# Two products in place of three for the first chunk of a feed-forward layer's second product

## What was changed

Chunk 0 uses 73 of 128 rows. The low half of its 64 hidden rows and a copy of their high half are stacked into one operand, multiplied by the high weights held twice (`w2_twice`). The choice rows stand twice in the high operand, at rows 0 to 17, against the high and the low half of b2 in `w2_lo`, beside the low weights of path 0. Two products a block of 128 tokens then replace three. The choice is built 18 wide from VectorE on, transposed, stored and loaded at that width; ScalarE makes the high copy, VectorE's low subtraction is issued for chunk 0 on 64 rows and for chunk 1 on its own, and ScalarE prepares the weights once.

```diff
-    oh_d = nc.dram_tensor("oh_scratch", (2, NP, TT), F16, kind="Internal").ap()
+    oh_d = nc.dram_tensor("oh_scratch", (2, 2 * NP, TT), F16, kind="Internal").ap()
...
+        w2_twice = sb("w2_twice", [P, D], F16)
...
-        oh = sb("oh", [P, SUB, NP], F16)
-        oh_t = sb("oh_t", [NP, TT], F16)
+        oh = sb("oh", [P, SUB, 2, NP], F16)
+        oh_t = sb("oh_t", [2 * NP, TT], F16)
...
+                load(w2_v[NP:2 * NP, 0, :], b2, w2_in)
...
-                    sp.dma_start(m[0:NP, 0, :], there).then_inc(mask_in[g % 2], 16)
+                    sp.dma_start(m[0:2 * NP, 0, :], there).then_inc(mask_in[g % 2], 16)
...
-                        v.tensor_tensor(oh[:, :, :], r_pr[:, :, :], r_top[:, :].unsqueeze(2).to_broadcast([P, SUB, NP]),
+                        v.tensor_tensor(oh[:, :, :, :], r_pr[:, :, :].unsqueeze(2).to_broadcast([P, SUB, 2, NP]),
+                                        r_top[:, :].unsqueeze(2).unsqueeze(3).to_broadcast([P, SUB, 2, NP]),
                                         ALU.is_equal).then_inc(oh_done, 1)
...
                     if c == 0:
+                        if g >= 1:
+                            dve.wait_ge(pair_done, g)
...
                 def masked_low(t, i):
                     c, n = GROUPS[i]
                     dve.wait_ge(hhi_done, groups_before(ph, t) + i + 1)
+                    if c == 0:
+                        v.tensor_tensor(chunk(hlo, t, 0)[0:DM, :], masked_chunk(t, 0)[DM:P, :], chunk(hhi, t, 0)[DM:P, :],
+                                        ALU.subtract)
+                        c, n = 1, n - 1
                     v.tensor_tensor(chunk(hlo, t, c, n), masked_chunk(t, c, n), chunk(hhi, t, c, n), ALU.subtract)\
                         .then_inc(hlo_done, 1)
...
-                    a.activation(oh_t[:, :], ps_oh[0:NP, 0:TT], ACT.Copy, scale=1.0 / WS).then_inc(ohT_done, 1)
+                    a.activation(oh_t[:, :], ps_oh[0:2 * NP, 0:TT], ACT.Copy, scale=1.0 / WS).then_inc(ohT_done, 1)
+
+                def pair_weights():
+
+                    act.wait_ge(w2_ready, 1)
+                    a.activation(w2_twice[0:DM, :], w2_hi[DM:P, 0, :], ACT.Copy)
+                    a.activation(w2_twice[DM:P, :], w2_hi[DM:P, 0, :], ACT.Copy)
+                    a.activation(w2_lo[0:NP, 0, :], w2_hi[0:NP, 0, :], ACT.Copy).then_inc(w2_paired, 1)
...
                     a.activation(chunk(hhi, t, c, n), masked_chunk(t, c, n), ACT.Copy).then_inc(hhi_done, 1)
+                    if i == 0:
+                        a.activation(chunk(hlo, t, 0)[DM:P, :], masked_chunk(t, 0)[DM:P, :], ACT.Copy).then_inc(pair_done, 1)
...
+                def paired_product(dst, high, pair, u, start):
+
+                    t_.matmul(dst, cols(pair, u * P, P), w2_twice[:, :], start=start, stop=False, skip_group_check=True)
+                    return t_.matmul(dst, cols(high, u * P, P), w2_lo[:, 0, :], start=False, stop=False,
+                                     skip_group_check=True)
...
+                    if c == 0:
+                        pe.wait_ge(pair_done, g + 1)
...
+                        elif c == 0:
+                            ins = paired_product(dst, high, low, u, u % 2 == 0)
```

More of the change, by code:

```diff
@@ L211, in macaron @@
         hm_done, hhi_done, hlo_done = sem("hm_done"), sem("hhi_done"), sem("hlo_done")
+        pair_done, w2_paired = sem("pair_done"), sem("w2_paired")
         o_psum, y_done, sq_done, r_eps, r_rstd = (sem("o_psum"), sem("y_done"), sem("sq_done"), sem("r_eps"),
@@ L233, in macaron @@
         block = ctx.enter_context(nc.Block())
-        W1_LOADS, W2_LOADS, ATTENTION_LOADS = 10, 5, 8
+        W1_LOADS, W2_LOADS, ATTENTION_LOADS = 10, 6, 8
         POOL_CONSTS = NP + 6
@@ L471, in spread @@
                     sp.wait_ge(oh_stored, 16 * (g + 1))
-                    sp.dma_start(m[DM:P, :, :], there[0::2, :].unsqueeze(0).to_broadcast([DM, HC, TT]))\
+                    sp.dma_start(m[DM:P, :, :], there[0:NP:2, :].unsqueeze(0).to_broadcast([DM, HC, TT]))\
                         .then_inc(mask_in[g % 2], 16)
-                    sp.dma_start(m[0:DM, 1:, :], there[1::2, :].unsqueeze(0).to_broadcast([DM, HC - 1, TT]))\
+                    sp.dma_start(m[0:DM, 1:, :], there[1:NP:2, :].unsqueeze(0).to_broadcast([DM, HC - 1, TT]))\
                         .then_inc(mask_in[g % 2], 16)
-                    sp.dma_start(m[0:NP, 0, :], there).then_inc(mask_in[g % 2], 16)
+                    sp.dma_start(m[0:2 * NP, 0, :], there).then_inc(mask_in[g % 2], 16)
                 def store(t):
@@ L1525, in ffn @@
                 one_hot(1)
+                if ph == 0:
+                    pair_weights()
                 masked_high(0, 0)
@@ L1861, in choice @@
                     for u in range(SUB):
-                        ins = t_.transpose(ps_oh[0:NP, u * P:(u + 1) * P], oh[:, u, :], ident16[:, :])
+                        ins = t_.transpose(ps_oh[0:2 * NP, u * P:(u + 1) * P],
+                                            oh[:, u, :, :].rearrange("p r e -> p (r e)"), ident16[:, :])
                     ins.then_inc(ohT_psum, 1)
+                def paired_product(dst, high, pair, u, start):
+                    t_.matmul(dst, cols(pair, u * P, P), w2_twice[:, :], start=start, stop=False, skip_group_check=True)
+                    return t_.matmul(dst, cols(high, u * P, P), w2_lo[:, 0, :], start=False, stop=False,
+                                     skip_group_check=True)
                 def path(t, c):
@@ L1886, in path @@
                                                        (w2_hi[:, c, :], w2_lo[:, c, :]))],
-                                                c == 0 and u % 2 == 0, c == LAST, skip=True)
+                                                False, c == LAST, skip=True)
                     if c == HC - 1:
@@ L1894, in turn @@
                         pe.wait_ge(w2_ready, 1)
+                        pe.wait_ge(w2_paired, 1)
                     if choose:
```

## The computation

```python
x = x + 0.5 * ffn(layernorm(x))      # x: (2, 4096, 256)
x = x + attention(layernorm(x))
x = x + 0.5 * ffn(layernorm(x))      # the same weights

def ffn(x):                           # 9 paths, DM = 64
    x_mixed = mix_kernel[0]*x[s-1] + mix_kernel[1]*x[s] + mix_kernel[2]*x[s+1]
    h = einsum('bsd,pdm->bspm', x_mixed, W1) + b1
    stacked = einsum('bspm,pmd->bspd', h, W2) + b2
    scores = tanh(x_mixed @ Wo1 + bo1) @ Wo2 + bo2
    weights = one_hot(argmax(scores), 9)
    collapsed = einsum('bspd,bsp->bsd', stacked, weights)
    return layernorm_affine(x + collapsed, gamma, beta)
```

## The kernel as it stood

| What | Value |
|---|---|
| median of three runs | 1434.1 us |
| profiled execution, its own time | 1429.62 us |
| its span in the trace | 1427.8 us |
| granted TensorE clock, mean | 0.985 |
| TensorE (PE) busy | 1330.3 us, 93% |
| VectorE (DVE) busy | 1150.4 us, 81% |
| ScalarE (ACT) busy | 923.0 us, 65% |
| GpSimd (POOL) busy | 314.5 us, 22% |
| chain that ended last | PE 72%, DVE 14%, ACT 6%, issue 4% |

### Its profile

One profiled execution on the slowest core, in us unless ns is written; L12 is line 12 of the kernel. 1 busy time (PEld: TensorE's weight loads), 2 busy tenths in 40 slices (PEclk: granted clock), 3 DMA queues, 4 the chain that ended last, 5 costly groups with the idle time before them and its releaser, 6 DMA issues.

```text
span 1427.8 us, 24659 instructions
## 1 busy us (share of the span) xinstructions
PE 1330.3 (93%) x7700; PEld 769.9 (54%) x7700; DVE 1150.4 (81%) x2295; ACT 923.0 (65%) x1717; POOL 314.5 (22%) x390
## 2 busy tenths in 40 slices
PE   4899999989999999998989999999998869999996
PEld 2577766754445454544444445454544336767764
DVE  7789999887778787778876778787878777888875
ACT  6676776465666766665865666766666876776741
POOL 2254454360101000310030101000310003444433
PEclk8999999999999999999999999999999999999998
DMA  6165554440010000102010010000102212555544
GB/s 178 35 157 141 138 153 123 123 119 0 31 45 16 29 30 0 46 0 90 30 45 1 30 45 16 29 30 1 45 1 91 72 36 60 144 137 140 128 107 118
DMA packets 91449, 98.43 MB, mean 69 GB/s; under 512 B 9035, under 2 KB 87380, under 8 KB 91348
## 3 DMA queue, kind: packets, MB, share of 16 engines
q1 hardware_dynamic: 86884, 80.91, 19.0%
q0 software_dynamic: 4464, 16.25, 6.0%
HBM read 55.43 MB, written 25.46 MB: 57 GB/s over the span
## 4 chain that ended last, share of the span: by engine, by line
PE 72%; DVE 14%; ACT 6%; issue 4%; DMA 0%; DVEq 0%; POOL 0%; ACTq 0%; SPq 0%; POOLq 0%
PE PS L1756 64%; PE PS L1882 3%; DVE R L1164 2%; DVE R L1158 2%; PE PS L1764 2%; DVE run_max L1152 2%; PE PS L1853 2%; ACT R L1596 2%; ACT R L1600 1%; DVE x_st L878 1%; ACT R L1555 1%; DVE R L849 1%; DVE R L959 1%; PE PS L1862 1%; DVE st L783 1%
## 5 line engine op out<-in xcount | busy, mean ns | idle before, releaser
L1756 PE MATMUL PS<-R 128*128 128x512 f16 (+3 forms) x3456 | 722.4, 364 | 37.0 <-DVE R L1164 27.6
L1756 PEld LDWEIGHTS PS<-R 128*128 128x128 f16 (+1 forms) x3456 | 327.5, 98 | 398.6 <-DVE R L1164 54.2
L1164 DVE TENSOR_TENSOR R<-R 128x512 f16<-128x512 f32 (+3 forms) x288 | 188.9, 656 | 99.4 <-ACT R L1600 97.6
L1587 ACT ACTIVATE R<-PS 128x512 f32 (+5 forms) x288 | 160.1, 557 | 160.5 <-PE PS L1756 160.4
L1596 ACT ACTIVATE R<-R 128x512 f32<-128x512 f32 (+4 forms) x288 | 169.6, 589 | 57.3 <-DVE R L1158 56.5
L1756 PE MATMUL PS<-R,w_hi 128*128 128x512 f16 x636 | 193.1, 386 | 9.4 <-DVE R L833 8.6
L1152 DVE TENSOR_TENSOR run_max<-run_max,R 128x512 f32<-128x512 f32 (+3 forms) x272 | 182.7, 672 | 8.4 <-DVE run_max L1152 1.7
L1756 PE MATMUL PS<-w_hi,R 128*128 128x256 f16 x1024 | 187.7, 273 | 1.5 <-DVE R L913 1.5
L1600 ACT ACTIVATE R<-R 128x512 f16<-128x512 f32 (+3 forms) x288 | 171.1, 594 | 26.7 <-ACT R L1596 0.4
L1158 DVE TENSOR_TENSOR R<-R,max_row 128x512 f32<-128x512 f32 (+4 forms) x288 | 187.0, 649 | 0.5 <-ACT max_row L1664 0.5
L1756 PE MATMUL PS<-w_lo,R 128*128 128x256 f16 x512 | 139.6, 273 | 0.0
(11 more groups left out here) (129 smaller groups left out, 1687.9 us busy)
## 6 DMA issues: line engine op xcount, KB each, us to landing
R<-x_scratch SPq DMA_DIRECT2D x48, 512.0 KB, 4.3
x_scratch<-R SPq DMA_DIRECT2D x32, 512.0 KB, 3.1
R<-R POOLq DMA_DIRECT2D x31, 512.0 KB, 4.6
R<-oh_scratch SPq DMA_DIRECT2D x32, 320.0 KB
R<-in_L_attn_x SPq DMA_DIRECT2D x16, 512.0 KB, 5.2
R<-oh_scratch SPq DMA_DIRECT2D x32, 256.0 KB
out<-R SPq DMA_DIRECT2D x16, 512.0 KB, 3.1
R<-in_L_ffn_W SPq DMA_DIRECT2D x2, 288.0 KB
```

The costliest lines, as they stand in the source:

```text
L1164: v.tensor_tensor(p_lo[:, i * TT + lo:(i + 1) * TT], pf[:, (i % 2) * TT + lo:(i % 2 + 1) * TT], p_hi[:, i * TT + lo:(i + 1) * TT], ALU.sub ...
L1587: a.activation(cols(ring, ring_m + i * TT + lo, TT - lo), ps_s[:, i, lo:], ACT.Abs, scale=1.0 / (QS * XS * D ** 0.5)).then_inc(abs_done, 1)
L1756: ins = t_.matmul(dst, w, xx, start=start and n == 0, stop=stop and n == last, skip_group_check=skip)
```

## Forecast, written ahead of the run

TensorE was taken to set the time in both feed-forward stages, VectorE as next limit; 14.0 - 2.2 - 0.9 - 0.3 = 10.6 us saved, 1434.1 - 10.6 = 1423.5 us, range 1419.5 to 1429.

## Measured

The kernel needs nearly the same time, 0.46% less.

The changed kernel takes 1426.95 us (median of eight runs, 1422.65 to 1432.96) against 1434.17 us for the kernel before in the same series: a ratio of 0.9954, 95% interval 0.9938 to 0.9970. The profiled execution of the changed kernel took 1431.81 us (span 1430.0), one of its longer ones; that of before had taken 1429.62 us, shorter than the runs of before. So the two traces are compared by stretch and not by their ends.

What follows compares the result with a forecast made beforehand.

Steps and rivals of the forecast that it cites:

- The products' saving: TensorE, first chunk, both feed-forward stages: four of twelve products fewer make 0.44 us a tile, over 32 tiles 14.0 us.
- The price of the added instructions: Per tile: ScalarE copy about 0.6 us; VectorE's second subtraction about 0.1 us more, 36 choice columns under 0.05 us.
- The second subtraction: VectorE, per tile: 1.22 us for 1024 columns becomes two of 512 at 0.68 us each, about 0.1 us more.
- ScalarE's copy: Per tile, a copy of 64 x 512, about 0.6 us, on an engine busy 27.5 to 29 of 40 us.
- a turn of 15.1 us still holds VectorE's 14.2 to 14.5 us of work: VectorE, the next limit, waits only 1.09 us in a turn; its work was said to fit the shorter turn.
- the 2.2 us given up: About five tiles where VectorE also takes sums of stored tiles and TensorE is at 38.95 of 40 us: no saving.
- those columns: VectorE, per tile: 36 more choice columns, claimed to add under 0.05 us.
- The slower way that was named: Second subtraction's whole 0.68 us on VectorE's path every turn, VectorE setting the turns: 1441.9 us; slower given chance 0.03.
- 10.6 us of gain: Whole kernel: 14.0 saved, less 2.2 in about five tiles, 0.9 in first and last tiles, 0.3 at the start.
- the forecast's split between the stages: Saving counted over 32 tiles of both feed-forward stages, except about five with sums of stored tiles; first and last tiles cost 0.9 us.

## Afterwards

### Why the prediction was right in direction and too large

**The products' saving: right.** The forecast was that eight products of 256 columns in place of twelve give back 0.44 us a tile at the full clock. In the second stage every full turn went from 15.55 to 15.11 us, and with the third product put back, all else as changed, it was 15.55 again. That stage and its tail gained 5.2 + 0.9 = 6.1 us outside its first turns.

**The price of the added instructions: nearly right by their durations.** The second subtraction was thought to add 0.1 us; 0.69 + 0.69 in place of 1.22 us is 0.16, though with the gaps around it VectorE's path became 0.29 us longer. ScalarE's copy took 0.63 us against 0.6, and no wait of TensorE was put down to it.

**The step that failed: that a turn of 15.1 us still holds VectorE's 14.2 to 14.5 us of work.** It was a sum of busy times; it took the instructions' durations as fixed and left out GpSimd, for which VectorE's work has to wait. In the first stage the turn became 15.88 us, longer than the 15.55 of before, and its last twelve turns, for which about 3 us of saving were counted (12 x 0.44, less the 2.2 us given up), cost 1.5 us more instead.

**The main cause of the outcome** is that the second stage turned the removed products into time and the first stage did not, because there VectorE's subtraction for the mixed x, unchanged in the code, grew from 1.22 to 1.98 us: it now begins while GpSimd's addition of beta (2.35 us over 128 x 1024) is running, and ends 1.09 us behind that addition. The turn is then a loop without TensorE: VectorE's `result` (the second product added to the layer's input), ScalarE's squares of it, GpSimd's root (one over the root of the variance) and addition, VectorE's subtraction and the rest of its turn: 8.22 + 1.09 + 6.57 = 15.88 us. With the third product put back alone the first stage's turn stayed at 15.88 us. With GpSimd's addition cut to one column it fell to 15.11. With the choice 9 wide again and the paired products kept, the addition began 0.72 us earlier, the subtraction took 1.27 us, the turn 15.17, and the kernel 1422.35 us against 1429.06 for the changed kernel in the same series.

**What lengthened the loop: the doubled choice and the split subtraction, not the faster TensorE.** Before, the same sum is 7.51 + 1.09 + 6.28 = 14.88 us (an estimate, with the 1.09 us measured in the changed kernel), so the loop had 0.67 us to spare in a turn of 15.55. The choice written twice (72 columns in place of 36, 0.23 in place of 0.22 us on VectorE) made GpSimd's root take 2.27 in place of 1.55 us, and the split subtraction made the rest of VectorE's turn 6.57 in place of 6.28 us. In the kernel before with the doubled choice alone the root took 2.26 us and VectorE's cycle 15.58 to 15.60 us; the time stayed (1433.77 against 1431.84 us, ratio 1.0009, interval 0.9995 to 1.0022), because VectorE fell behind TensorE by only 0.04 us a turn, and its `result` had ended 0.35 us before TensorE needed it; eight turns just used that up. The forecast priced those columns as "under 0.05 us" of VectorE and left GpSimd out of the sum altogether.

**What the faster TensorE did** was to lengthen the subtraction, not the turn. VectorE used to wait 1.09 us for TensorE right ahead of it, and waits 0.35 us in the changed kernel. Of these 0.74 us the saved products account for 0.44: with the third product put back the subtraction begins 7.77 us behind `result`, not 7.33, and ends at the same 9.31. The other 0.29 is a lead that VectorE lost: its `result` used to end 0.35 us before TensorE needed it, and now TensorE stands waiting and starts 0.05 us behind it.

**The slower way that was named did not come about as told.** It had the second subtraction's whole 0.68 us on VectorE's path in every turn of both stages, and VectorE setting the turns. VectorE did come to set the turns, but in the first stage alone, and the second subtraction put 0.29 us on its path there. The 0.76 us that came on top were in the subtraction for the mixed x; in the second stage that one took 1.37 us and VectorE still waited for TensorE.

**The clock was not in the forecast.** In four profiles with two products for the first chunk the third turn of the first stage took 17.84 to 17.98 us, in three with three products 15.62 to 15.63, at a granted clock that had fallen to 0.50 between 50 and 54 us in the four (0.93 before the change, 0.78 and 0.86 in the other two with three products): about 2.3 us. At the start of the second stage the same turn took 15.22 to 19.4 us from profile to profile, in kernels of both kinds. TensorE's wait just before does not decide it: it was 3.22 us before the change, and 3.52 us both in the changed kernel and with the third product put back. Why the first stage's fall follows the number of products was not tried.

**The sum.** Forecast were 10.6 us of gain, measured 7.2 (4.3 to 8.9 by the interval), and 2.8 by the medians when the same two kernels ran again (ratio 0.9970, 0.9958 to 0.9983). The second stage paid about 6 us and the first gave 1.5 back, which leaves 4.6, or 2.3 with the clock in the third turn. The rest is not explained: the first three turns of the second stage took from 43.4 to 48.1 us in the seven profiles, a spread as large as what is left to explain. The total of 1426.95 us lies within the forecast range of 1419.5 to 1429 us, but that is in part luck: the forecast's split between the stages did not hold, and the second median of the same kernel, 1429.06 us, lies just outside.

### What to carry to other kernels

A dependent loop that leaves the bounding engine out (here `result`, squares, root, addition, subtraction and the rest of VectorE's turn) sets a floor for the turn. Add it up before a gain is promised: 14.88 us of loop in a turn of 15.55 leaves 0.67 us for everything the change adds to it, on any engine, and sums of busy time do not show that. When the bounding engine gets faster, the waits for it shrink, and an instruction can slide onto one of another engine from which that wait had kept it apart; look at what runs beside each instruction behind such a wait, GpSimd above all. Where two stages run the same code with different slack, as here with and without input sums, cost the change in each by itself.

### What the runs showed of the hardware that was not expected

A VectorE subtraction with both inputs in SBUF does not share with a GpSimd addition; what is left of it is done only when the addition has ended. With the addition ending 8.22 to 8.23 us behind VectorE's `result`, a subtraction begun 7.33 us behind `result` took 1.98 us and one begun at 7.77 took 1.54, and both ended at 9.31, 1.09 us after the addition. In the kernel before with the doubled choice alone, eight successive turns had it begin from 8.05 down to 7.76 us and take from 1.26 up to 1.56, again with the end at 9.30 to 9.32. With the addition reduced to 0.19 us it began at 7.33 and took 1.22. VectorE's masking instructions, which read one operand from PSUM (128x512), took 0.75 us beside that addition and 0.75 us where it was cut to 0.19 us. The Trainium skill, page SBUF — State Buffer, section Who interferes with whom, says that a VectorE instruction with two SBUF inputs contends with a GpSimd instruction that reads SBUF, and that one with at most one such input, outside the 2-port modes, does not; the traces agree in both halves.

GpSimd's root of 4 elements a partition took 1.03 to 1.11 us in the last turns of a stage, 1.55 us in a full turn before and 2.26 with the doubled choice. In the kernel before it also took 2.02 and 2.23 us in two late turns of the first stage, with the choice 9 wide. Where the 0.71 us come from was not isolated.
